# A transformer layer with routed experts on one core: the first chunk of the last mix on VectorE, the last chunk in two half banks

## The chip, the cores and the metric

The kernel runs on one core of a Trainium2 chip. The metric is the device time of one execution in microseconds (us). The engines are TensorE (PE, with its weight loads shown apart as PEld), VectorE (DVE), ScalarE (ACT), GpSimd (POOL) and SyncE (SP, which here only issues DMAs). ACT issues some DMAs too. Each engine works through its own list of instructions in order, and engines wait for one another on semaphores. PE writes to PSUM, which has eight banks of 512 fp32 columns here.

## The reference

An input of 2048 tokens with 128 features goes through linear attention, a feed-forward part and layer norms, and then through a mixture of eight experts, of which each token uses two. Only the last lines matter here:

```python
mult, sel = _sparse_mixer_routing(logits)      # two weights and two experts for each token
w = jnp.sum(mult[:, :, None] * (sel[:, :, None] == jnp.arange(E)[None, None, :]), axis=1)
h = jax.nn.silu(jnp.einsum('th,ehf->etf', x, w1)) * jnp.einsum('th,ehf->etf', x, w3)
out = jnp.einsum('etf,efh,te->th', h, w2, w)
...
x = _layernorm(x + _L0_ffn_ref(x, ...), axis=-1)
```

For each token the result is the layer norm, without scale and shift, of its `x` plus the two expert results, each times its weight.

## The kernel before, in words

The experts' results are written row by row to `routed_results` in HBM. The last stage starts when the last of these rows have landed. It treats the 2048 tokens as `NT` = 16 tiles of 128 tokens, in `CH` = 4 chunks of `TC` = 4 tiles. A tile is 128 partitions by 128 fp32 features.

1. SP (L456) and ACT (L625) load the two expert results of every token back from HBM into `yab`, SP the first results (k = 0) and ACT the second (k = 1), chunk by chunk, 256 KB each. Both loads of chunk c count up the semaphore `y_in[c]`.
2. DVE computes the two weights `mult` of each token, and `spread` (L1395) makes of each weight column a diagonal matrix `diag`: 32 of them, two for each tile.
3. PE runs some matmuls that only keep it busy (`keep_warm`, L648), copies the rows `x2` of each chunk into a bank by a matmul with the identity (L982), and then adds the two products `diag` times `yab` of each tile (L988). The trace counts each fp32 matmul as two passes, so a chunk of eight matmuls has 16. Each chunk has a bank of its own, (0, 5, 1, 6). After a chunk PE counts up `mix_psum`.
4. DVE takes the moments of each tile out of the bank (`bn_stats` L1437, `bn_aggr` L1440) and counts up `fmv_ready`. ACT takes the root of the variance (`last_deviation`, L630, counts up `fsd_ready`). DVE makes of it the reciprocal `frstd` and the shift `fshift` (`last_scale`, L1429 and L1430). The scale of chunk c - 1 stands behind the moments of chunk c, and ACT takes the root of chunk c + 1 before it normalises chunk c.
5. ACT normalises the chunks 0 to 2 from the bank into `fin` (L638), four instructions each. DVE normalises chunk 3 (L1447). SP stores each chunk of `fin` (L462) when it is complete, waiting for `out_ready` of ACT three times and for `rest_ready` of DVE once, and then waits for all stores.

The order of each engine's work is the order in which the code is written; nothing plans it.

Of the kernel before, what the change touches and what calls it, by code (L numbers as in the profile page):

```python
# [8 lines left out]
ALU = mybir.AluOpType  # L9
ACT = mybir.ActivationFunctionType  # L10
AX = mybir.AxisListType

P = 128
T = 2048
D = 128
# [3 lines left out]
TOPK = 2  # L19
FC = F // P  # L20
NT = T // P
CH = 4
TC = NT // CH
# [100 lines left out]
def build(nc, a, const, iconst, out):  # L124
# [3 lines left out]
    with ctx:  # L128
# [9 lines left out]
        ident = cst[:, C_ID:C_ID + P]  # L138
# [4 lines left out]
        rows = sb("rows", [P, NT, TOPK, ROW])  # L143
# [7 lines left out]
        fsd, frstd, fshift = sb("fsd", [P, NT]), sb("frstd", [P, NT]), sb("fshift", [P, NT])  # L151
# [29 lines left out]
        mult = sb("mult", [P, NT, TOPK])  # L181
# [51 lines left out]
        diag = sb("diag", [P, NT, TOPK, P])  # L233
        yab = sb("yab", [P, TOPK, NT, D])
        fin = sb("fin", [P, NT, D])

        bank = [ctx.enter_context(nc.psum_tensor(f"bank{i}", [P, CW], F32)) for i in range(8)]
# [15 lines left out]
        s = {n: sem(n) for n in names}  # L253
# [102 lines left out]
        def pair_b(h):  # L356
            return bank[6 - 5 * h]

        def mix_bank(c):
            return bank[(0, 5, 1, 6)[c]]  # L360

        def mixed(n):
            return mix_bank(n // TC)[:, n % TC * P:(n % TC + 1) * P]

        def x2_chunk(c):
            return rows[:, c * TC:(c + 1) * TC, 0, 0:D]
# [5 lines left out]
        def _(sp):  # L372
# [81 lines left out]
                sp.wait_ge(ys_out[u], 16 * len(range(u, TILES, UNROLL)))  # L454
            for c in range(CH):
                sp.dma_start(yab_chunk(c, 0), y_chunk(c, 0)).then_inc(y_in[c], 16)  # L456
            for c in range(CH):
                if c + 1 < CH:
                    sp.wait_ge(s["out_ready"], c + 1)
                else:  # L460
                    sp.wait_ge(s["rest_ready"], 1)
                sp.dma_start(chunk(out_h, c), chunk(fin, c)).then_inc(s["stored"], 16)  # L462
            sp.wait_ge(s["stored"], 16 * CH)


        @block.scalar
        def _(act):
# [166 lines left out]
            for c in range(CH - 1):  # L634
                last_deviation(c + 1)
                act.wait_ge(s["fshift_ready"], c + 1)
                for n in range(c * TC, (c + 1) * TC):
                    ins = nc.scalar.activation(fin[:, n, :], mixed(n), ACT.Identity, bias=fshift[:, n:n + 1],  # L638
                                               scale=frstd[:, n:n + 1])
                ins.then_inc(s["out_ready"], 1)  # L640


        @block.tensor
        def _(pe):
# [6 lines left out]
            for stage, c in PE_KEYS:  # L651
# [23 lines left out]
                else:  # L675
# [4 lines left out]
                    for j in range(TC):  # L680
                        n = c * TC + j
# [296 lines left out]
            pe.wait_ge(s["sil_done"], SINGLES)  # L978
            pe.wait_ge(s["hid_ready"], SINGLES)
            keep_warm(4, 16)  # L980
            for c in range(CH):
                nc.tensor.matmul(mix_bank(c)[:, :], ident, x2_chunk(c), start=True, stop=False)  # L982
            for c in range(CH):
                pe.wait_ge(s["mult_ready"], TC * (c + 1))
                pe.wait_ge(y_in[c], 16 * TOPK)
                for j in range(TC):
                    for k in range(TOPK):
                        mm = nc.tensor.matmul(mixed(c * TC + j), diag[:, c * TC + j, k, :], yab[:, k, c * TC + j, :],  # L988
                                              start=False, stop=(j == TC - 1 and k == TOPK - 1))
                mm.then_inc(s["mix_psum"], 1)  # L990


        @block.gpsimd
# [46 lines left out]
        def _(dve):  # L1040
            step_ = [0]

            def link(ins):

                step_[0] += 1
                ins.then_inc(s["dve_step"], 1)
                dve.wait_ge(s["dve_step"], step_[0])
# [344 lines left out]
            def spread(n):  # L1392

                for k in range(TOPK):
                    ins = nc.vector.tensor_scalar(diag[:, n, k, :], ident, mult[:, n, k:k + 1], None, ALU.mult)  # L1395
                ins.then_inc(s["mult_ready"], 1)
# [22 lines left out]
            v_out(SINGLES - 2)  # L1419
            v_out(SINGLES - 1)  # L1420
            multipliers()
            for n in range(NT):
                spread(n)


            def last_scale(c):
                n0, n1 = c * TC, (c + 1) * TC
                dve.wait_ge(s["fsd_ready"], c + 1)
                link(nc.vector.reciprocal(frstd[:, n0:n1], fsd[:, n0:n1]))  # L1429
                nc.vector.scalar_tensor_tensor(fshift[:, n0:n1], fmv[:, n0:n1, 0], -1.0, frstd[:, n0:n1], ALU.mult,  # L1430
                                               ALU.mult).then_inc(s["fshift_ready"], 1)

            for c in range(CH):
                n0, n1 = c * TC, (c + 1) * TC
                dve.wait_ge(s["mix_psum"], c + 1)
                for n in range(n0, n1):
                    ins = nc.vector.bn_stats(fstats[:, n, :], mixed(n))  # L1437
                link(ins)
                for n in range(n0, n1):
                    ins = nc.vector.bn_aggr(fmv[:, n, :], fstats[:, n, :])  # L1440
                ins.then_inc(s["fmv_ready"], 1)
                if c >= 1:
                    last_scale(c - 1)
            last_scale(CH - 1)
            dve.wait_ge(s["fshift_ready"], CH)
            for n in range(NT - TC, NT):
                ins = nc.vector.tensor_scalar(fin[:, n, :], mixed(n), frstd[:, n:n + 1], fshift[:, n:n + 1], ALU.mult,  # L1447
                                              ALU.add)
            ins.then_inc(s["rest_ready"], 1)
# [44 lines left out]
```

## Time and profile before

| what | value |
|---|---|
| three timed runs | 241.14, 241.79, 241.71 us; median 241.71 |
| the profiled execution's own time | 240.16 us |
| span of the profiled execution, first to last instruction | 238.4 us |
| mean granted TensorE clock | 0.979 |
| busy: PE / PEld / DVE / ACT / POOL | 87% / 76% / 58% / 46% / 36% of the span |
| PE's 64 passes of the last mix | 224.06 to 231.44 us |
| last normalisation of DVE | ends at 234.84 us |

Positions in the trace are microseconds from the span's start. The shares are means over the whole program; the last stage, in which the change lies, takes only the last 20 us, so it is read from its own rows. The granted clock is 1.00 where TensorE runs at 2.4 GHz and 0.50 where it runs at 1.2 GHz.

### The profile page before, as it was taken

What the parts mean: (1) busy time and instruction counts of PE and PEld (TensorE: products, weight loads), DVE (VectorE), ACT (ScalarE), POOL (GpSimd) and SP (SyncE); (2) the same over time, 40 slices, a digit from 0 to 9 for tenths busy, and PEclk for the clock granted to TensorE, in tenths of its full rate; (3) what the DMA queues carried; (4) which work ended last, traced back from release to release, by engine and by line L of the source; (5) the groups of instructions that cost most, each with busy time, mean ns of one, the idle gap of its engine ahead of it and who ended that gap; (6) DMA issues with size and microseconds to landing.
All of it is one profiled execution on the core that took longest, in us unless ns stands there. A gap on an engine that the chain in (4) does not pass through costs nothing.

```text
span 238.4 us, 4673 instructions
## 1 busy us (share of the span) xinstructions
PE 206.5 (87%) x1450; PEld 180.3 (76%) x1450; DVE 137.3 (58%) x507; ACT 108.6 (46%) x219; POOL 84.6 (36%) x92
## 2 busy tenths in 40 slices
PE   0789998999989979798983999989999899989780
PEld 0577697596858779586873999989999798878580
DVE  4066979956693879457951344744343433438583
ACT  2137767767686452753431322323332225462053
POOL 8090800000017673576771333343433334333000
PEclk9999999999999997999998899999999999999997
DMA  5989940000001111411979376657694521001913
GB/s 124 244 298 386 389 123 0 3 1 0 3 0 57 46 46 55 102 47 46 176 160 364 138 283 226 233 200 258 233 346 167 181 72 33 22 25 48 317 59 141
DMA packets 28743, 33.67 MB, mean 141 GB/s; under 512 B 3200, under 2 KB 18560, under 8 KB 28720
## 3 DMA queue, kind: packets, MB, share of 16 engines
q1 hardware_dynamic: 25040, 27.18, 35.4%
q0 software_dynamic: 2528, 4.96, 7.1%
q10 hardware_dynamic: 1152, 1.25, 1.5%
q8 instruction: 13, 0.21, 0.4%
q14 instruction: 10, 0.08, 0.1%
HBM read 13.52 MB, written 7.27 MB: 87 GB/s over the span
## 4 chain that ended last, share of the span: by engine, by line
PE 52%; DMA 16%; DVE 11%; issue 7%; POOL 4%; ACT 4%; SPq 3%; ACTq 1%; DVEq 0%; POOLq 0%
PE bank L889 6%; PE bank L817 5%; DMA routed_results<-xbo,xs 5%; PE bank L878 4%; PE bank L775 3%; DMA bq<-in_L_attn_bq 3%; DMA xs<-routed_rows 3%; PE bank L795 3%; PE bank L988 3%; PE bank L796 3%; PE bank L797 3%; POOL routed_rows L1019 2%; DMA routed_rows<-rows,dest 2%; PE bank L667 2%; PE bank L708 2%
## 5 line engine op out<-in xcount | busy, mean ns | idle before, releaser
L1026 POOL DMA_INDIRECT routed_results<-xbo,xs x39 | 37.7, 968 | 62.8 <-DVE xbo L1295 36.3
L1019 POOL DMA_INDIRECT routed_rows<-rows,dest x32 | 31.3, 977 | 56.8 <-DVE dest L1362 48.0
L795 PE MATMUL bank<-pair_high,staged 128*128 128x256 f32 x96 | 28.9, 301 | 0.4 <-issue 0.4
L796 PE MATMUL bank<-pair_low,staged 128*128 128x256 f32 x96 | 27.6, 288 | 0.0
L797 PE MATMUL bank<-pair_high,staged 128*128 128x256 f32 x96 | 27.6, 287 | 0.0
L1289 DVE TENSOR_TENSOR pair_hidden<-pair_sigmoid,bank 128x512 f32<-128x512 f32 x24 | 16.5, 687 | 16.2 <-PE bank L797 16.1
L817 PE MATMUL bank<-ew,pair_hidden 128*128 x192 | 23.4, 275 | 0.0
L817 PEld LDWEIGHTS bank<-ew,pair_hidden 128*128 128x128 f32 x192 | 22.6, 192 | 0.1
L536 ACT ACTIVATE pair_sigmoid<-bank 128x512 f32<-128x512 f32 x24 | 14.3, 597 | 16.1 <-PE bank L797 16.1
L795 PEld LDWEIGHTS bank<-pair_high,staged 128*128 128x128 f32 x96 | 18.8, 196 | 0.6 <-issue 0.6
L796 PEld LDWEIGHTS bank<-pair_low,staged 128*128 128x128 f32 x96 | 18.9, 197 | 0.0
L797 PEld LDWEIGHTS bank<-pair_high,staged 128*128 128x128 f32 x96 | 18.9, 196 | 0.0
L532 ACT CAST pair_high<-bank 128x256 fp32r<-128x256 f32 x12 | 4.5, 372 | 30.0 <-PE bank L787 30.0
L775 PE MATMUL bank<-ew,xbo 128*128 x120 | 16.7, 284 | 1.0 <-DVE xbo L1279 0.6
L889 PE MATMUL bank<-w,hT 128*128 128x128 f32 x128 | 16.9, 275 | 0.0
L775 PEld LDWEIGHTS bank<-ew,xbo 128*128 128x128 f32 x120 | 15.3, 196 | 2.1 <-issue 1.7
L522 ACT ACTIVATE qT<-bank 128x512 f32<-128x512 f32 x15 | 9.0, 597 | 15.3 <-PE bank L710 13.9
L889 PEld LDWEIGHTS bank<-w,hT 128*128 128x128 f32 x128 | 15.6, 192 | 0.0
L878 PE MATMUL bank<-x1T,w 128*128 128x512 f32 x32 | 15.6, 604 | 0.0
L648 PE MATMUL bank<-cst 128*128 128x128 f32 x94 | 13.6, 299 | 1.3 <-DVE xs_low L1266 1.3
L708 PE MATMUL bank<-ew_parts,xs_high 128*128 x30 | 13.8, 460 | 0.9 <-issue 0.8
L648 PEld LDWEIGHTS bank<-cst 128*128 128x128 f32 x94 | 12.6, 212 | 1.9 <-DVE xs_low L1266 1.4
(219 smaller groups left out, 436.1 us busy)
## 6 DMA issues: line engine op xcount, KB each, us to landing
staged<-ew_parts SPq DMA_DIRECT2D x24, 512.0 KB, 3.7
ew<-in_L_ffn_w SPq DMA_DIRECT2D x4, 1024.0 KB, 8.8
xs<-routed_rows SPq DMA_DIRECT2D x12, 130.0 KB, 2.8
routed_rows<-fill SPq DMA_DIRECT2D x8, 130.0 KB, 4.7
x<-in_L_attn_x SPq DMA_DIRECT2D x4, 256.0 KB, 7.2
yab<-routed_results SPq DMA_DIRECT2D x4, 256.0 KB, 5.4
yab<-routed_results ACTq DMA_DIRECT2D x4, 256.0 KB, 6.4
out<-fin SPq DMA_DIRECT2D x4, 256.0 KB, 2.5
```

The source lines that it names most:

```text
L648: nc.tensor.matmul(bank[b][:, 0:P], ident, ident, start=True, stop=True)
L708: nc.tensor.matmul(acc, xh, wh, start=start, stop=False)
L775: mm = nc.tensor.matmul(out_rows, hidT[:, b, f * P:(f + 1) * P], ew2[:, bass.ds(wcol + f * D, D)], start=(f == 0), stop=(f == FC - 1))
L795: nc.tensor.matmul(out, wh, pxh[:, k % 2, :], start=True, stop=False)
L796: nc.tensor.matmul(out, wh, pxl[:, k % 2, :], start=False, stop=False)
L797: mm = nc.tensor.matmul(out, wl, pxh[:, k % 2, :], start=False, stop=True)
L817: mm = nc.tensor.matmul(bank[7][:, t * P:(t + 1) * P], phid[:, k % 2, o:o + P], ew2[:, bass.ds(wcol + f * D, D)], start=(f == 0), stop=(f ...
L878: nc.tensor.matmul(bank[5 + f % 2][:, :], w1[:, f * P:(f + 1) * P], x1T[:, c, :], start=True, stop=True).then_inc(s["h_psum"], 1)
L889: mm = nc.tensor.matmul(r2(j), hT[:, f, j * P:(j + 1) * P], w2[:, f, :], start=False, stop=(f == FC - 1))
L1019: nc.gpsimd.indirect_dma_start(xs_dram[:, :], bass.IndirectOffsetOnAxis(dest[:, n, k:k + 1], 0), rows[:, n, k, :], None).then_inc(routed[c ...
L1026: nc.gpsimd.indirect_dma_start(y_dram[:, :], bass.IndirectOffsetOnAxis(xs[:, u, D:D + 1].bitcast(I32), 0), ys[:, u % YS, :], None).then_in ...
L1289: nc.vector.tensor_tensor(phid[:, k % 2, h * CW:(h + 1) * CW], psil[:, h, :], pair_b(h)[:, :], ALU.mult).then_inc(s["phid_ready"], 1)
```

## The change

Chunk 0 no longer goes through PE. DVE waits for `y_in[0]` and computes `fin` = `yab[0]` * `mult[0]` + `x2` for its four tiles and then adds `yab[1]` * `mult[1]`, eight `scalar_tensor_tensor` in SBUF. The moments and ACT's normalisation of chunk 0 read and write `fin` in place. `spread` is made for the tiles 4 to 15 only. Chunk 3 is mixed in two halves of two tiles, in banks 1 and 6, each with its own `mix_psum`. ACT normalises the first half and issues its store itself; DVE normalises the second half, which SP stores. The core of the diff:

```diff
+        def half_of(n):
+            return bank[1 + 5 * (n % TC // 2)]
         def mixed(n):
-            return mix_bank(n // TC)[:, n % TC * P:(n % TC + 1) * P]
+            if n < TC:
+                return fin[:, n, :]
+            if n < NT - TC:
+                return bank[0 if n < 2 * TC else 5][:, n % TC * P:(n % TC + 1) * P]
+            return half_of(n)[:, n % 2 * P:(n % 2 + 1) * P]
+        def last_half(t, h):
+            return t[:, NT - TC + 2 * h:NT - TC + 2 * h + 2, :]
...
+            sp.wait_ge(s["rest_ready"], 1)
+            sp.dma_start(last_half(out_h, 1), last_half(fin, 1)).then_inc(s["stored"], 16)
+            sp.wait_ge(s["stored"], 16 * (CH + 1))
...
+            act.wait_ge(s["fshift_ready"], CH)
+            for n in range(NT - TC, NT - TC + 2):
+                ins = nc.scalar.activation(fin[:, n, :], mixed(n), ACT.Identity, bias=fshift[:, n:n + 1],
+                                           scale=frstd[:, n:n + 1])
+            ins.then_inc(s["out_ready"], 1)
+            act.wait_ge(s["out_ready"], CH)
+            act.dma_start(last_half(out_h, 0), last_half(fin, 0)).then_inc(s["stored"], 16)
...
-            for c in range(CH):
-                nc.tensor.matmul(mix_bank(c)[:, :], ident, x2_chunk(c), start=True, stop=False)
-            for c in range(CH):
-                pe.wait_ge(s["mult_ready"], TC * (c + 1))
+            nc.tensor.matmul(bank[0][:, :], ident, x2_chunk(1), start=True, stop=False)
+            nc.tensor.matmul(bank[5][:, :], ident, x2_chunk(2), start=True, stop=False)
+            for h in range(2):
+                nc.tensor.matmul(half_of(2 * h)[:, 0:2 * P], ident, last_half(rows[:, :, 0, 0:D], h), start=True, stop=False)
+            for c in range(1, CH):
+                pe.wait_ge(s["mult_ready"], TC * c)
                 pe.wait_ge(y_in[c], 16 * TOPK)
...
-            for n in range(NT):
+            for n in range(TC, NT):
                 spread(n)
+            dve.wait_ge(y_in[0], 16 * TOPK)
+            for n in range(TC):
+                ins = nc.vector.scalar_tensor_tensor(fin[:, n, :], yab[:, 0, n, :], mult[:, n, 0:1], rows[:, n, 0, 0:D],
+                                                     ALU.mult, ALU.add)
+            link(ins)
+            for n in range(TC):
+                ins = nc.vector.scalar_tensor_tensor(fin[:, n, :], yab[:, 1, n, :], mult[:, n, 1:2], fin[:, n, :],
+                                                     ALU.mult, ALU.add)
+            link(ins)
...
+            last_moments(0, TC).then_inc(s["fmv_ready"], 1)
+            for c in range(1, CH - 1):
+                dve.wait_ge(s["mix_psum"], c)
+                last_moments(c * TC, (c + 1) * TC).then_inc(s["fmv_ready"], 1)
+                last_scale(c - 1)
+            dve.wait_ge(s["mix_psum"], CH - 1)
+            last_moments(NT - TC, NT - TC + 2)
+            last_scale(CH - 2)
+            dve.wait_ge(s["mix_psum"], CH)
+            last_moments(NT - TC + 2, NT).then_inc(s["fmv_ready"], 1)
             last_scale(CH - 1)
             dve.wait_ge(s["fshift_ready"], CH)
-            for n in range(NT - TC, NT):
+            for n in range(NT - TC + 2, NT):
                 ins = nc.vector.tensor_scalar(fin[:, n, :], mixed(n), frstd[:, n:n + 1], fshift[:, n:n + 1], ALU.mult,
```

`link` makes DVE wait for its own last instruction.

PE's list before, from the copies of `x2` to the end of the program; each row is one instruction or several alike, and in brackets stand the semaphores that it waits for:

```order
L982 MATMUL bank0<-rows,cst 128x512
L982 MATMUL bank5<-rows,cst 128x512
L982 MATMUL bank1<-rows,cst 128x512
L982 MATMUL bank6<-rows,cst 128x512
L988 MATMUL bank0<-yab,diag 128x128 [waits y_in0,mult_ready]
L988 MATMUL bank0<-yab,diag 128x128 x7
L988 MATMUL bank5<-yab,diag 128x128 [waits y_in1,mult_ready]
L988 MATMUL bank5<-yab,diag 128x128 x7
L988 MATMUL bank1<-yab,diag 128x128 [waits y_in2,mult_ready]
L988 MATMUL bank1<-yab,diag 128x128 x7
L988 MATMUL bank6<-yab,diag 128x128 [waits y_in3,mult_ready]
L988 MATMUL bank6<-yab,diag 128x128 x7
```

The same place of PE's list in the changed program:

```order
L995 MATMUL bank0<-rows,cst 128x512
L996 MATMUL bank5<-rows,cst 128x512
L998 MATMUL bank1<-rows,cst 128x256
L998 MATMUL bank6<-rows,cst 128x256
L1006 MATMUL bank0<-yab,diag 128x128 [waits y_in1,mult_ready]
L1006 MATMUL bank0<-yab,diag 128x128 x7
L1006 MATMUL bank5<-yab,diag 128x128 [waits y_in2,mult_ready]
L1006 MATMUL bank5<-yab,diag 128x128 x7
L1006 MATMUL bank1<-yab,diag 128x128 [waits y_in3,mult_ready]
L1006 MATMUL bank1<-yab,diag 128x128 x3
L1006 MATMUL bank6<-yab,diag 128x128 x4
```

Eight matmuls and 512 of the copied columns are gone, and the first mix of PE now waits for `y_in[1]`.

ACT's list before, from its second root to the end:

```order
L638 ACTIVATE fin<-bank0,fshift,frstd 128x128 [waits fshift_ready]
L638 ACTIVATE fin<-bank0,fshift,frstd 128x128 x3
L630 ACTIVATE fsd<-fmv 128x4 [waits fmv_ready]
L638 ACTIVATE fin<-bank5,fshift,frstd 128x128 [waits fshift_ready]
L638 ACTIVATE fin<-bank5,fshift,frstd 128x128 x3
L630 ACTIVATE fsd<-fmv 128x4 [waits fmv_ready]
L638 ACTIVATE fin<-bank1,fshift,frstd 128x128 [waits fshift_ready]
L638 ACTIVATE fin<-bank1,fshift,frstd 128x128 x3
```

The same place of ACT's list in the changed program:

```order
L645 ACTIVATE fin<-fin,fshift,frstd 128x128 [waits fshift_ready]
L645 ACTIVATE fin<-fin,fshift,frstd 128x128 x3
L637 ACTIVATE fsd<-fmv 128x4 [waits fmv_ready]
L645 ACTIVATE fin<-bank0,fshift,frstd 128x128 [waits fshift_ready]
L645 ACTIVATE fin<-bank0,fshift,frstd 128x128 x3
L637 ACTIVATE fsd<-fmv 128x4 [waits fmv_ready]
L645 ACTIVATE fin<-bank5,fshift,frstd 128x128 [waits fshift_ready]
L645 ACTIVATE fin<-bank5,fshift,frstd 128x128 x3
L650 ACTIVATE fin<-bank1,fshift,frstd 128x128 [waits fshift_ready]
L650 ACTIVATE fin<-bank1,fshift,frstd 128x128
L654 DMA out<-fin 128x256 [waits out_ready]
```

ACT has two tiles and a store more at its end, and its first four tiles now come out of SBUF.

## Rows read from the trace of the kernel before

**Rows 1.** Chain of waits, last 20 us: start us, us, what.

```profile
218.97 4.96 DMA yab<-routed_results
...
224.06 7.40 PE bank L988 x64
...
231.49 0.90 DVE fstats L1437 x4
```

**Rows 2.** Timeline, ACT's issues of `yab`, chunks 1 and 2: start us, us.

```profile
219.35 0.46 ACTq L625 DMA_DIRECT2D yab<-routed_results  x1
...
219.84 0.45 ACTq L625 DMA_DIRECT2D yab<-routed_results  x1
```

**Rows 3.** DMA issues, the same two: KB, us from issue to landing.

```profile
yab<-routed_results ACTq DMA_DIRECT2D x1, 256.0 KB, 5.8
...
yab<-routed_results ACTq DMA_DIRECT2D x1, 256.0 KB, 7.0
```

**Rows 4.** Timeline of DVE, last stage: start us, us, line, operation, idle before.

```profile
226.12 0.89 DVE L1437 BATCH_NORM_STATS2 fstats<-bank 128x6 f32<-128x128 f32 x4 [2.78 <-PE bank L988]
227.05 0.38 DVE L1440 BATCH_NORM_AGGREGATE fmv<-fstats 128x2 f32<-128x6 f32 x4
...
227.91 0.89 DVE L1437 BATCH_NORM_STATS2 fstats<-bank 128x6 f32<-128x128 f32 x4 [0.48 <-PE bank L988]
...
229.31 0.16 DVE L1430 SCALAR_TENSOR_TENSOR fshift<-fmv,frstd 128x4 f32<-128x4 f32 x1
...
233.47 1.37 DVE L1447 TENSOR_SCALAR fin<-bank,frstd,fshift 128x128 f32<-128x128 f32 x4
```

**Rows 5.** Timeline of ACT: last stage, and a normalisation out of SBUF.

```profile
229.51 1.50 ACT L638 ACTIVATE fin<-bank,fshift,frstd 128x128 f32<-128x128 f32 x4
...
231.29 1.50 ACT L638 ACTIVATE fin<-bank,fshift,frstd 128x128 f32<-128x128 f32 x4
...
72.18 1.65 ACT L577 ACTIVATE rows<-rows,shift,rstd 128x128 f32<-128x128 f32 x4 [0.44 <-DVE shift L1126]
```

**Rows 6.** Timeline of PE: the copies, and matmuls at 89 us.

```profile
218.86 3.60 PE L982 MATMUL bank<-rows,cst 128*128 128x512 f32 x8
...
89.12 2.91 PE L648 MATMUL bank<-cst 128*128 128x128 f32 x12
```

**Rows 7.** Groups of DVE instructions: busy us, mean ns of one, idle before.

```profile
L1395 DVE TENSOR_SCALAR diag<-cst,mult 128x128 f32<-128x128 f32 x32 | 6.4, 285 | 0.0
...
L1096 DVE SCALAR_TENSOR_TENSOR kvb<-bv_b,gsum,bank 128x128 f32<-128x128 f32 x1 | 0.3, 334 | 0.0
```

**Rows 8.** Timeline, SP's issues of the last two stores: start us, us.

```profile
234.61 0.33 SPq L462 DMA_DIRECT2D out<-fin  x1
...
234.99 0.43 SPq L462 DMA_DIRECT2D out<-fin  x1
```

**Rows 9.** DMA issues, the same two stores: KB, us to landing.

```profile
out<-fin SPq DMA_DIRECT2D x1, 256.0 KB, 2.5
...
out<-fin SPq DMA_DIRECT2D x1, 256.0 KB, 3.0
```

**Rows 10.** Stretches: length, busy PE PEld DVE ACT POOL, granted clock, DMA, GB/s.

```profile
124.20:128.70 4.50, 0.00 (x0) 0.00 (x0) 0.00 (x0) 0.00 (x0) 1.42 (x2) 1.00 0.97 341
128.75:129.25 0.50, 0.49 (x4) 0.46 (x5) 0.00 (x0) 0.04 (x1) 0.00 (x0) 1.00 1.04 389
129.50:132.75 3.25, 3.25 (x17) 3.25 (x16) 0.71 (x2) 1.17 (x3) 0.96 (x1) 0.50 0.70 244
133.00:136.00 3.00, 3.00 (x28) 3.00 (x28) 1.45 (x4) 0.97 (x2) 0.88 (x1) 1.00 0.51 197
...
224.10:228.00 3.90, 3.90 (x35) 3.90 (x36) 1.36 (x9) 0.21 (x1) 0.00 (x0) 1.00 0.72 272
...
231.50:235.00 3.50, 0.00 (x0) 0.00 (x0) 3.18 (x16) 3.01 (x9) 0.00 (x0) 1.00 0.39 150
235.30:238.40 3.10, 0.00 (x0) 0.00 (x0) 0.00 (x0) 0.00 (x0) 0.00 (x0) 0.50 0.49 169
```

More of the change, by code:

```diff
@@ L357, in pair_b @@
             return bank[6 - 5 * h]
-        def mix_bank(c):
-            return bank[(0, 5, 1, 6)[c]]
+        def half_of(n):
+            return bank[1 + 5 * (n % TC // 2)]
         def mixed(n):
-            return mix_bank(n // TC)[:, n % TC * P:(n % TC + 1) * P]
+            if n < TC:
[5 more added lines that the diff above has]
+            return t[:, NT - TC + 2 * h:NT - TC + 2 * h + 2, :]
         def x2_chunk(c):
@@ L456, in _ @@
                 sp.dma_start(yab_chunk(c, 0), y_chunk(c, 0)).then_inc(y_in[c], 16)
-            for c in range(CH):
[L458 to L461, printed above, removed]
+            for c in range(CH - 1):
+                sp.wait_ge(s["out_ready"], c + 1)
                 sp.dma_start(chunk(out_h, c), chunk(fin, c)).then_inc(s["stored"], 16)
-            sp.wait_ge(s["stored"], 16 * CH)
+            sp.wait_ge(s["rest_ready"], 1)
+            sp.dma_start(last_half(out_h, 1), last_half(fin, 1)).then_inc(s["stored"], 16)
+            sp.wait_ge(s["stored"], 16 * (CH + 1))
         @block.scalar
@@ L980, in _ @@
             keep_warm(4, 16)
-            for c in range(CH):
-                nc.tensor.matmul(mix_bank(c)[:, :], ident, x2_chunk(c), start=True, stop=False)
-            for c in range(CH):
-                pe.wait_ge(s["mult_ready"], TC * (c + 1))
+            nc.tensor.matmul(bank[0][:, :], ident, x2_chunk(1), start=True, stop=False)
[4 more added lines that the diff above has]
+                pe.wait_ge(s["mult_ready"], TC * c)
                 pe.wait_ge(y_in[c], 16 * TOPK)
                 for j in range(TC):
+                    n = c * TC + j
+                    ends = j == TC - 1 or (j == 1 and c == CH - 1)
                     for k in range(TOPK):
-                        mm = nc.tensor.matmul(mixed(c * TC + j), diag[:, c * TC + j, k, :], yab[:, k, c * TC + j, :],
-                                              start=False, stop=(j == TC - 1 and k == TOPK - 1))
-                mm.then_inc(s["mix_psum"], 1)
+                        mm = nc.tensor.matmul(mixed(n), diag[:, n, k, :], yab[:, k, n, :],
+                                              start=False, stop=(ends and k == TOPK - 1))
+                    if ends:
+                        mm.then_inc(s["mix_psum"], 1)
         @block.gpsimd
@@ L1431, in last_scale, with last_moments @@
                                                ALU.mult).then_inc(s["fshift_ready"], 1)
-            for c in range(CH):
-                n0, n1 = c * TC, (c + 1) * TC
-                dve.wait_ge(s["mix_psum"], c + 1)
+            def last_moments(n0, n1):
                 for n in range(n0, n1):
@@ L1440, in _ @@
                     ins = nc.vector.bn_aggr(fmv[:, n, :], fstats[:, n, :])
-                ins.then_inc(s["fmv_ready"], 1)
-                if c >= 1:
-                    last_scale(c - 1)
+                return ins
+            last_moments(0, TC).then_inc(s["fmv_ready"], 1)
[8 more added lines that the diff above has]
+            last_moments(NT - TC + 2, NT).then_inc(s["fmv_ready"], 1)
             last_scale(CH - 1)
             dve.wait_ge(s["fshift_ready"], CH)
-            for n in range(NT - TC, NT):
+            for n in range(NT - TC + 2, NT):
                 ins = nc.vector.tensor_scalar(fin[:, n, :], mixed(n), frstd[:, n:n + 1], fshift[:, n:n + 1], ALU.mult,
```

## Prediction

> **What bounds the kernel now.** I read the chain of waits first, then the loads of `yab`, the three engines of the last stage one by one, and last the granted clock. The chain shows that everything in question lies in the last 20 us: the load of `yab` runs until 223.93, PE then works without a pause until 231.46, and from there DVE alone carries the last chunk to the end [rows 1]. So a change in this stage is worth what it takes off one of three things: the wait for `yab`, PE's 64 passes, or the tail behind them.
>
> PE is the pace maker. Its first chunk starts at 224.06 and DVE takes it up at 226.12, 2.06 us later; the last is taken up at 231.49 [rows 1, 4]. Three chunks lie between, so one costs (231.49 - 226.12) / 3 = 1.79 us, and 0.27 us pass from PE's end to DVE's start. ACT is as full: its first four normalisations start at 229.51, the next four at 231.29 [rows 5], so a chunk costs 1.78 us there, the root of the next chunk included. DVE needs 1.56 us for a chunk (227.91 to the end of its shift at 229.47) and then waits for PE [rows 4].
>
> **The base sum, with TensorE's clock left at 1.00.**
>
> PE: the copies of `x2` into the banks lose a quarter of their columns, 3.60 x 3/4 = 2.70 us, and end at 218.86 + 2.70 = 221.56 [rows 6]. The first mix is now chunk 1, which waits for `y_in[1]`. ACT's load of chunk 1 is issued at 219.35 and lands 5.8 us later, at 225.15 [rows 2, 3]; with the 0.13 us that PE needed before (the load's end at 218.97 + 4.96 = 223.93, PE at 224.06 [rows 1]) PE starts at 225.28. So of the 1.79 us that leave PE, 1.22 go to a later start, and PE's end comes only 0.57 us earlier. Chunk 1 is ready for DVE at 225.28 + 2.06 = 227.34, chunk 2 at 229.13, the two halves of chunk 3 at 230.02 and 230.92. Chunk 2's load lands at 219.84 + 7.0 = 226.84 [rows 2, 3], 0.2 us before PE wants it.
>
> DVE: 8 of 32 diagonals go, but DVE idled until 226.12 anyway, so that is worth nothing. Added are eight products of 128x128 from SBUF with a scalar per row. No such operation stands in the trace. From below: a diagonal, 6.4 / 32 = 0.20 us at DVE's own pace; from above: 1.37 / 4 = 0.34, the normalisation out of PSUM with two scalars per row [rows 4, 7]. The nearest row is the one `scalar_tensor_tensor` of this size with such a scalar, 0.334 us alone [rows 7]; in a row, instructions overlap by 0.085 (a diagonal lasts 0.285 and costs 0.20), so I take 0.25 each and 0.33 for the last of each four: 2.2 us with the gaps. From 223.97 that ends at 226.2, and the moments (226.12 to 227.43 before, 1.31 us [rows 4]) at 227.55. Chunk 1's moments therefore begin at 227.58 instead of 227.34: the mix hides, but for a quarter of a microsecond, in the wait for PE.
>
> ACT: it may start chunk 0 when DVE has the moments of chunk 1 and the shift of chunk 0. Before, this came 1.60 us after those moments began (227.91 to 229.51 [rows 4, 5]); now 227.58 + 1.60 = 229.18, only 0.33 us earlier. From there ACT has no pause: chunk 0, now out of SBUF, 1.65 instead of 1.50 [rows 5], with the root 1.93; chunk 1 1.78; then four tiles of chunk 2 and two of chunk 3, 6 x 0.375 = 2.25. That is 5.96 us, to 235.14. DVE normalises its two tiles meanwhile, 0.7 us, and SP stores them behind chunk 2, off the path. So **the last engine is now ACT at 235.14, where it was DVE at 234.84** (233.47 + 1.37 [rows 4]): the last chunk's halving is taken back by the two tiles that ACT got.
>
> Stores: before, the last issue came at 234.99 and landed 3.0 us later at 237.99, 0.41 before the span's end; the store before it landed 2.5 us after 234.61, at 237.11 [rows 8, 9]. So 256 KB cost 0.88 behind one another, and half of it 0.44. The new last store carries 128 KB from 235.2: at best 2.5 - 0.44 = 2.06 us, at worst 2.5; I take 2.3. End 235.2 + 2.3 + 0.41 = 237.9, that is **-0.5 us**, between -0.7 and -0.3 by the store alone, -0.7 and +0.1 by the product alone.
>
> **What the shorter PE work does to the clock.** PE now stands still from 221.56 to 225.28, 3.7 us, where it stood still for 1.6 (222.46 to 224.06). The profile shows what this core's clock does in such gaps [rows 10]. With a gap of 4.5 us from 124.2, the grant was still 1.00 when PE began again and fell to 0.50 some 0.7 us into the work; it stayed there until 132.75 and was back at 1.00 by 133.0. After the last matmul at 231.46 it was 1.00 to 235.0 and 0.50 from 235.3. After the 1.6 us gap of this stage it stayed 1.00. 3.7 us is far nearer to the gaps that lost the clock than to the one that kept it. At 1.2 GHz (0.50) a pass of 128 columns takes 2.91 / 12 = 0.24 us [rows 6], at 2.4 GHz (1.00) 1.79 / 16 = 0.11, so a chunk at the lower level takes twice as long, 3.58 us.
>
> The Trainium skill, TensorE: Matmul & The Clock Gate, section "HAM oscillation", describes the same: a wait for a DMA between two bursts of matmuls lets the clock drop, and the next burst starts cold. The trace agrees (0.50 granted from 129.5); by this rule the result is the first case below, without it the base sum.
>
> If all of chunk 1 runs at 0.50, it is ready at 225.28 + 3.58 + 0.27 = 229.13; DVE's moments start there and no longer at 227.58, and ACT at 230.76. ACT's 5.96 us follow unshortened (chunk 2 and both halves come early enough even if the clock comes back only at 228.6), to 236.7, the store to 239.45: +1.05 us. If the clock falls only 0.7 us after the start, as at 129.5, 0.7 us of chunk 1 are still fast, and the cost is 0.7 less: +0.35. Falls ahead of the start cost the whole, so I take +0.8.
>
> **Rivals.**
> *A, forecast: the clock falls.* +0.35 to +1.05, taken +0.8. For it: [rows 10]. Against it: the gap is 0.8 us shorter than the one at 124.2. 0.56.
> *B: the clock holds, and ACT is the bound.* -0.5. For it: 1.6 us did no harm, and at 235.0, 3.5 us behind the last matmul, the grant was still 1.00. 0.25.
> *C: the other side, faster.* The clock holds and a product costs 0.20: the mix is over at 225.7 and its moments at 227.1, so that PE's 227.34 decides again; ACT starts at 228.95 and ends at 234.9, and with a store of 2.06 us the end is 237.4, -1.0. It decides once product and store together end 0.22 us earlier than in the base sum, and the overlapped paces in [rows 7] and the half store don't exclude that. 0.14.
> *D: the clock falls and doesn't come back in this stage.* Three chunks at 3.58 put the last half at 236.3; two tiles' moments, root and normalisation (half of the 3.35 us from 231.49 to 234.84, and the root) add 2.0, the store 2.85: +2.8. Against it: the clock came back at 133.0 under steady work. 0.05.
>
> **How the numbers follow.** The profiled execution took 240.16 us, 1.55 below the median of the three timed runs, 241.71; I add the difference to the median. A gives 241.71 + 0.8 = 242.5, B 241.2, C 240.7, D 244.5. 0.3% is 0.72 us, about what a measurement here can tell from no change. A is the likeliest and gives the predicted time; its own range is 242.0 to 242.8, and about 0.4 of its 0.56 lie above +0.72. B is all "same". So slower 0.40 + 0.05 = 0.45, same 0.16 + 0.25 = 0.41, faster 0.14. The range that leaves out about 2 in 10 goes from 240.9 (most of C out) to 243.4 (D out).
>
> **What would show it.** In the changed profile: PE's mixing starts near 225.3 with the grant falling to 0.50 near it, and 16 passes of chunk 1 last 3 to 3.6 us; the products take 0.25 us each; ACT runs without a pause from its first normalisation to the last store, about 6 us. The forecast is wrong if the grant stays at 1.00 over the gap (then B or C, told apart by the products' pace), if chunk 1's load lands earlier than 225.1, or if ACT's six last tiles don't end the chain.

## The result and the profile after

| | before | after |
|---|---|---|
| median of the timed executions (22 each) | 241.75 us | 243.1 us |
| ratio after to before, 95% interval | | 1.0078 [1.0051, 1.0105] |
| span of the profiled execution | 238.4 us | 243.4 us |
| first load of `yab` issued by SP, position in the span | 218.95 | 222.06 |
| **last stage**: from that issue to the end of the span | 19.45 us | 21.34 us |

The change costs about 1.9 us (0.0078 x 241.75), between 1.2 and 2.5, by this ratio, which leaves out executions more than 1.5% above the fastest of their kernel; the medians of all 22 lie 1.35 us apart. The two profiled spans differ by more, 5.0 us, but 3.11 us of it lie ahead of the last stage, where the code is the same (in the profiles whose code up to there is this one, the first load of `yab` was issued anywhere from 218.6 to 222.6 us). So below the **length of the last stage** is compared, and every position in it is counted from the first load that SP issues.

The timeline of after, last stage (start us, us, engine, line, operation; in brackets idle time and what ended it), which answers to [rows 4, 5, 6]:

```profile
223.69 1.03 PE L998 MATMUL bank<-rows,cst 128*128 128x256 f32 x4
228.17 8.18 PE L1006 MATMUL bank<-yab,diag 128*128 128x128 f32 x48 [3.46 <-DMA yab<-routed_results]
...
226.81 1.14 DVE L1446 SCALAR_TENSOR_TENSOR fin<-yab,mult,rows 128x128 f32<-128x128 f32 x4 [1.92 <-DMA yab<-routed_results]
227.98 1.14 DVE L1450 SCALAR_TENSOR_TENSOR fin<-yab,mult,fin 128x128 f32<-128x128 f32 x4
...
231.96 0.89 DVE L1464 BATCH_NORM_STATS2 fstats<-bank 128x6 f32<-128x128 f32 x4 [1.52 <-PE bank L1006]
...
234.61 0.89 DVE L1464 BATCH_NORM_STATS2 fstats<-bank 128x6 f32<-128x128 f32 x4 [1.09 <-PE bank L1006]
...
233.56 1.65 ACT L645 ACTIVATE fin<-fin,fshift,frstd 128x128 f32<-128x128 f32 x4
235.94 0.20 ACT L637 ACTIVATE fsd<-fmv 128x4 f32<-128x4 f32 x1 [0.74 <-DVE fmv L1467]
236.21 1.50 ACT L645 ACTIVATE fin<-bank,fshift,frstd 128x128 f32<-128x128 f32 x4
...
239.32 0.81 ACT L650 ACTIVATE fin<-bank,fshift,frstd 128x128 f32<-128x128 f32 x2
240.17 0.34 ACTq L654 DMA_DIRECT2D out<-fin  x1
```

The same stretch of after with the granted clock (start:end, length, busy time of PE, PEld, DVE, ACT, POOL, then the clock), which answers to [rows 10]:

```profile
225.00:226.50 1.50, 0.00 (x0) 0.00 (x0) 0.00 (x0) 0.00 (x0) 0.00 (x0) 1.00 0.96 326
226.50:227.00 0.50, 0.00 (x0) 0.00 (x0) 0.19 (x1) 0.00 (x0) 0.00 (x0) 0.78 0.99 328
227.00:233.50 6.50, 5.33 (x25) 5.36 (x26) 4.81 (x26) 0.41 (x2) 0.00 (x0) 0.50 0.46 173
233.50:234.00 0.50, 0.50 (x6) 0.50 (x6) 0.02 (x1) 0.45 (x2) 0.00 (x0) 0.89 0.00 0
234.00:236.00 2.00, 2.00 (x21) 2.00 (x20) 1.33 (x9) 1.26 (x5) 0.00 (x0) 1.00 0.00 0
```

The reader sees the whole chain here. PE stands still for 3.46 us. In the middle of that gap, about 1.4 us before the mix starts, the clock falls to 0.50, and it stays there for 6.8 us: PE's 25 passes take 5.33 us there, where 21 take 2.00 us at 1.00. Chunk 1 reaches DVE at 231.96, 3.79 us after PE's start instead of 2.06 [rows 1, 4], and chunk 2 is late too, at 234.61. Therefore ACT, which should run without a pause, waits 0.74 us for the moments of chunk 2.

The last stores of after, by size (KB, us from issue to landing), which answer to [rows 9]:

```profile
out<-fin SPq DMA_DIRECT2D x2, 256.0 KB, 2.5
out<-fin SPq DMA_DIRECT2D x1, 128.0 KB, 2.8
out<-fin ACTq DMA_DIRECT2D x1, 128.0 KB, 2.8
```

A half takes longer than a whole chunk does on the median (2.5), and only 0.2 us less than the last whole chunk of before, which was issued as close behind another store and took 3.0 [rows 8, 9].

### The profile page after: what moved, and what is told of

Same layout as the page of the kernel before. It is cut to its first block, busy times and chain, and to the rows that moved or that the text cites. A ratio compares the mean times of both kernels' runs of the same rounds, so it can differ in the third digit from the quotient of the medians.

```text
span 243.4 us, 4641 instructions
## 1 busy us (share of the span) xinstructions
PE 207.2 (85%) x1434; PEld 182.0 (75%) x1434; DVE 138.5 (57%) x505; ACT 109.4 (45%) x221; POOL 84.1 (35%) x92
## 4 chain that ended last, share of the span: by engine, by line
PE 50%; DMA 16%; DVE 11%; issue 7%; SPq 5%; POOL 4%; ACT 4%; ACTq 0%; POOLq 0%; DVEq 0%
PE bank L903 6%; DMA routed_results<-xbo,xs 4%; PE bank L831 4%; DMA xs<-routed_rows 4%; PE bank L892 4%; PE bank L789 3%; DMA x<-in_L_attn_x 3%; SPq L422 3%; PE bank L1006 3%; PE bank L809 3%; POOL routed_rows L1038 2%; PE bank L811 2%; PE bank L810 2%; DMA yab<-routed_results 2%; DMA routed_rows<-rows,dest 2%
## 5 line engine op out<-in xcount | busy, mean ns | idle before, releaser
L903 PEld LDWEIGHTS bank<-w,hT 128*128 128x128 f32 x128 | 15.6, 192 | 0.0
L892 PE MATMUL bank<-x1T,w 128*128 128x512 f32 x32 | 15.6, 604 | 0.0
```

The lines of the kernel that those rows point to most:

```text
L892: nc.tensor.matmul(bank[5 + f % 2][:, :], w1[:, f * P:(f + 1) * P], x1T[:, c, :], start=True, stop=True).then_inc(s["h_psum"], 1)
L903: mm = nc.tensor.matmul(r2(j), hT[:, f, j * P:(j + 1) * P], w2[:, f, :], start=False, stop=(f == FC - 1))
```

## The experiments

The theory: the new gap of TensorE costs, through its clock; the rest of the change would be a small gain. The rivals: it is the work itself that costs, the mix on DVE, the split of the last chunk over two engines or its two stores.

**Filling the gap** (e1). Matmuls that write a free bank keep PE busy between the copies and the mix; everything else is the change.

```diff
+            keep_warm(4, 14)
             for c in range(1, CH):
```

> The changed kernel with 14 more matmuls on PE that only keep it busy, between the copies of x2 and the wait for chunk 1 (14 x 0.224 = 3.1 us of the gap of 3.7). Theory (the clock): the grant stays at 1.00 through the mix, 48 passes take 5.4 us, and the stretch from the first load of yab to the span's end, 19.4 us before and 21.3 in the changed profile, falls to about 19.4 (the base sum's 235.2 for ACT's end, and the 2.8 us that the half stores took); time 1.9 us below the changed kernel, about equal to the kernel before (-0.5 to +0.3). Rival (ACT's two tiles and the split store cost it): the stretch stays above 20.5 us and the time 1 to 2 us above the kernel before, whatever the clock does.

Measured: median 240.96 us, ratio to before 0.9981 [0.9938, 1.0024], stage 18.74 us. Timeline of this kernel, PE and ACT:

```profile
221.66 3.29 PE L662 MATMUL bank<-cst 128*128 128x128 f32 x28
225.30 5.60 PE L1007 MATMUL bank<-yab,diag 128*128 128x128 f32 x48 [0.36 <-DMA yab<-routed_results]
...
229.04 1.65 ACT L645 ACTIVATE fin<-fin,fshift,frstd 128x128 f32<-128x128 f32 x4
...
233.85 0.82 ACT L650 ACTIVATE fin<-bank,fshift,frstd 128x128 f32<-128x128 f32 x2
```

The granted clock of this kernel, same columns as above:

```profile
225.30:231.00 5.70, 5.59 (x48) 5.40 (x48) 5.36 (x34) 2.37 (x8) 0.00 (x0) 1.00 0.32 122
```

The 48 passes last 5.60 us instead of 8.18, and ACT ends 15.51 us after the first load instead of 18.07. The stage is even 0.7 us shorter than before, below the 19.4 that was expected. The work of the change, put there whole, costs nothing that these runs can show; the gap does.

**The mix alone** (e2): chunk 0 on DVE, the last chunk whole in one bank, normalised by DVE and stored by SP, as before.

```diff
...
-            for h in range(2):
-                nc.tensor.matmul(half_of(2 * h)[:, 0:2 * P], ident, last_half(rows[:, :, 0, 0:D], h), start=True, stop=False)
+            nc.tensor.matmul(bank[1][:, :], ident, x2_chunk(3), start=True, stop=False)
...
```

> Only the first part of the change: chunk 0 mixed by DVE, chunk 3 whole in one bank, normalised by DVE and stored by SP as before. Theory (the clock): PE's gap is the same 3.7 us, so the grant falls to 0.50 and the stretch from the first load of yab to the end is 20.5 to 21.5 us, the time +1 to +2 us against the kernel before. Rival (the half banks cost it): the stretch is 19.4 or less and the time within 0.5 us of the kernel before.

Measured: 241.32 us, ratio 1.0059 [1.0014, 1.0105], stage 20.38 us, gap of PE 3.64 us. Granted clock:

```profile
224.90:225.95 1.05, 1.04 (x9) 1.05 (x10) 1.02 (x5) 0.00 (x0) 0.00 (x0) 1.00 1.05 406
226.10:229.25 3.15, 3.15 (x17) 3.15 (x16) 2.53 (x18) 0.41 (x2) 0.00 (x0) 0.50 0.13 47
229.50:232.10 2.60, 2.60 (x24) 2.44 (x22) 1.49 (x10) 1.77 (x6) 0.00 (x0) 1.00 0.11 43
```

The gap, the fall and the price are there without the split: the stage is 0.1 us shorter than expected and lies with the shorter ones of the whole change, 20.3 to 20.5 us (table below).

**The halves alone** (e3): chunk 0 stays on PE; only the last chunk is split.

```diff
...
-            for c in range(1, CH):
-                pe.wait_ge(s["mult_ready"], TC * c)
+            for c in range(CH):
+                pe.wait_ge(s["mult_ready"], TC * (c + 1))
...
```

> Only the second part of the change: chunk 0 stays with PE in a bank, chunk 3 in two half banks, normalised and stored by two engines. Theory (the clock): PE's gap is the 1.6 us of before, the grant stays at 1.00, and ACT's two more tiles (end 235.3 against DVE's 234.84) and the split store leave the stretch at 19.4 to 20.0 us and the time at 0 to +0.6 us. Rival (the half banks cost it): stretch 21 us, time +1.5 to +2.

Measured: 241.0 us, ratio 1.0011 [0.9974, 1.0049], stage 19.43 us. PE waits 1.46 us, and the clock holds over all 64 passes:

```profile
224.60:232.00 7.40, 7.35 (x64) 7.22 (x64) 4.41 (x30) 2.24 (x8) 0.00 (x0) 1.00 0.41 151
```

The split of the last chunk neither costs nor gains: 19.43 against 19.45 us.

**The gap without the change** (e4): the kernel before without its 16 warming matmuls.

```diff
-            keep_warm(4, 16)
```

> The kernel before without the 16 matmuls that only keep PE busy ahead of the copies; all of the mix as before, and it starts at the same moment, since it waits for the loads. PE's gap grows from 1.6 to 5.2 us. Theory (the clock): the grant falls to 0.50, the first chunk takes 3.6 us instead of 1.8 and perhaps the second too; the stretch grows from 19.4 to between 21 and 23 us, time +1.7 to +3.5 us. Rival (the clock is no matter here, it is the work moved to DVE and ACT): stretch 19.4, time unchanged.

Measured: 244.54 us, ratio 1.0156 [1.0103, 1.0208], stage 21.64 us, gap 5.13 us. Granted clock:

```profile
222.00:225.00 3.00, 0.00 (x0) 0.00 (x0) 3.00 (x17) 0.00 (x0) 0.00 (x0) 1.00 0.49 128
225.25:231.75 6.50, 4.72 (x22) 4.75 (x23) 2.00 (x11) 0.00 (x0) 0.00 (x0) 0.50 0.71 253
```

A gap alone, with nothing of the change, makes the stage 2.2 us longer. The time rose by more, 3.8 us (0.0156 x 240.59, between 2.5 and 5.0, from six executions), and what the rest is stays open. With these four the cause is settled, and the rivals fall. What stayed open was the size.

**Five more profiles of the changed kernel** (e5, e6, e13, e14, e15), with no edit.

> The changed kernel once more, nothing edited, for one more profile of it. The stage is measured from the first load of the mixed rows that SyncE issues to the end of the span: 19.45 us in the profile of before, 21.34 us in the first profile of after. Theory (the cost is the clock, and its size depends on when the clock falls): TensorE's gap of 3.4 to 3.7 us is there again, the clock falls to 0.50 somewhere between 3 us ahead of the restart and 2 us behind it; if it falls behind the restart the low stretch is about 3.4 us long and the stage 20.2 to 20.7 us, if ahead of it about 6.8 us long and the stage 21.0 to 21.6 us. Rival (the size lies in the stores and in the split, whatever the clock does): the stage is 21.0 to 21.6 us also where the clock falls late or not at all.

> The same kernel a third time, for the same question, since one profile shows only one moment at which the clock falls. Theory: as for the look before it, 20.2 to 20.7 us with a fall behind the restart, 21.0 to 21.6 us with a fall ahead of it, below 19.5 us if the clock holds. Rival: 21.0 to 21.6 us in each case.

> The changed kernel, nothing edited, a fourth profile of it. Theory (the size has two values, set by the moment of the fall against the restart of TensorE): a fall behind the restart gives a stage of 20.4 to 20.7 us (20.52 and 20.5 so far), a fall ahead of it one of 21.2 to 21.6 us (21.34 so far); the timed mean of +1.9 us asks for most of the falls to lie ahead. Rival (the fall always lies behind, the first profile was an accident, and the rest of the timed difference is made elsewhere in the program): 20.4 to 20.7 us here and in the next two.

> A fifth profile of the changed kernel. Theory: 20.4 to 20.7 us with a fall behind the restart, 21.2 to 21.6 us with one ahead of it, and at least one of this and its two neighbours ahead. Rival: behind in each.

> A sixth profile of the changed kernel. Theory: 20.4 to 20.7 us with a fall behind the restart, 21.2 to 21.6 us with one ahead of it, and at least one of this and its two neighbours ahead. Rival: behind in each.

Measured, with the first profile of after and the runs in which the clock held. "Fall" is the moment at which the grant drops, read from its mean over quarter microseconds, against PE's restart:

| profile | gap | fall against restart | time at 0.50 | ACT starts | ACT ends | ACT's end to span's end | stage |
|---|---|---|---|---|---|---|---|
| after | 3.46 | 1.4 before | 6.8 | 11.50 | 18.07 | 3.27 | 21.34 |
| e14 | 3.49 | 0.7 before | 6.8 | 11.54 | 18.43 | 3.24 | 21.67 |
| e15 | 3.64 | 0.3 before | 3.4 | 11.43 | 17.15 | 3.24 | 20.39 |
| e6 | 3.52 | 0.2 behind | 3.4 | 11.34 | 17.19 | 3.31 | 20.50 |
| e5 | 3.56 | 1.0 behind | 3.4 | 10.70 | 17.23 | 3.29 | 20.52 |
| e13 | 3.36 | 1.4 behind | 3.4 | 10.16 | 17.02 | 3.27 | 20.29 |
| e1, clock held | 0.36 | | | 9.88 | 15.51 | 3.23 | 18.74 |

The granted clock of e13, the latest fall:

```profile
227.45:228.75 1.30, 1.30 (x12) 1.30 (x13) 1.27 (x6) 0.00 (x0) 0.00 (x0) 1.00 1.04 402
228.85:232.10 3.25, 3.25 (x18) 3.25 (x17) 2.15 (x16) 0.94 (x4) 0.00 (x0) 0.50 0.11 35
```

And of e14, the longest stage:

```profile
226.00:227.25 1.25, 0.00 (x0) 0.00 (x0) 0.53 (x3) 0.00 (x0) 0.00 (x0) 1.00 0.97 336
227.40:234.00 6.60, 5.92 (x28) 5.95 (x29) 4.34 (x24) 0.94 (x4) 0.00 (x0) 0.50 0.37 140
```

In these six profiles the price has two values: the low stretch lasts 3.4 us, and the stage 20.3 to 20.5 us, or it lasts 6.8 us, and the stage 21.3 to 21.7 us. My dividing line, ahead of the restart or behind it, was not exact: e15 fell 0.3 us ahead and still had the short stretch, so its 20.39 us missed the expectation for a fall ahead. e13 and e14 lie 0.1 us outside the ranges expected for them. The rival that the fall always lies behind fell with e14. Within the short ones the moment hardly matters. Where the clock falls late, chunk 1 is early and ACT starts at 10.16 us, but the same 3.4 us then lie on chunk 2. The ACT rows of e13:

```profile
231.57 1.65 ACT L645 ACTIVATE fin<-fin,fshift,frstd 128x128 f32<-128x128 f32 x4
234.24 0.21 ACT L637 ACTIVATE fsd<-fmv 128x4 f32<-128x4 f32 x1 [1.02 <-DVE fmv L1467]
```

ACT waits 1.02 us in its second step and gives back what it had gained; its ends lie within 0.21 us of one another.

**A shorter gap** (e7 and e16): 6 fillers in place of 14.

```diff
+            keep_warm(4, 6)
             for c in range(1, CH):
```

> After with 6 filling matmuls in place of 14 between the copies and the mixing: TensorE then waits some 2.5 to 2.8 us for the mixed rows, longer than the 1.9 us of before and shorter than the 3.5 us of after. Theory (what costs is the idle stretch of TensorE, through the clock): if a wait of this length is survived by the clock, the mixing runs at 1.00 and the stage (from the first load that SyncE issues to the end) takes 18.6 to 18.9 us, a ratio of 0.997 to 1.000; if the clock falls the stage is 20 us or longer and the ratio 1.004 or more. Rival (the gain of the run with 14 fillers came from a later or different start of the mixing matmuls and not from the clock): the stage is near 20 us although the records show 1.00.

> The kernel with 6 fillers once more: a gap of 2.4 us, in which the clock fell 1.2 us behind the restart in its first profile (stage 20.68 us), while the timed ratio, 1.0026, lies between that of a held clock (0.998) and that of after (1.008). Theory (a gap of this length loses the clock in some executions and keeps it in others): either the clock holds and the stage is 18.6 to 19.0 us, or it falls behind the restart and the stage is 20.4 to 20.7 us. Rival (a fixed price between the two, whatever the clock): 19.3 to 20.0 us.

Measured: 242.38 us, ratio 1.0026 [0.9992, 1.0061]. The two profiles differ. In e7, with a gap of 2.38 us, the clock fell 1.2 us behind the restart and the stage took 20.68 us:

```profile
228.60:229.75 1.15, 1.15 (x10) 1.15 (x11) 1.12 (x5) 0.00 (x0) 0.00 (x0) 1.00 1.07 413
229.90:233.00 3.10, 3.10 (x16) 3.10 (x16) 2.24 (x16) 0.48 (x3) 0.00 (x0) 0.50 0.10 34
```

In e16, with 2.11 us, it held, and the stage took 18.78 us:

```profile
227.70:233.20 5.50, 5.48 (x48) 5.43 (x48) 5.16 (x33) 2.13 (x8) 0.00 (x0) 1.00 0.33 123
```

So one kernel has both outcomes 1.9 us apart, and a timed ratio between them; the rival's fixed price between the two (19.3 to 20.0 us) fell.

**The longest gap** (e12): after without its 16 warming matmuls.

```diff
-            keep_warm(4, 16)
```

> After without its 16 warming matmuls ahead of the copies, so that TensorE's gap before the mix grows from 3.5 to some 5.4 us and the clock has fallen well before the mix begins. Nothing else moves: the copies end 1.9 us earlier, and nothing waits for them but the mix. Theory (the size of the loss is set by how much of the mix runs at 0.50, and a fall ahead of the restart gives the long stretch of some 6.8 us): chunk 1 and about half of chunk 2 run at 0.50, ScalarE waits for chunk 2, the stage is 21.0 to 21.6 us and the ratio 1.008 to 1.013, at or above that of after. Rival (the 21.3 us of the first profile of after was an accident of that run, and after costs 20.5 us whenever the clock falls): the stage is 20.3 to 20.7 us here too.

Measured: 242.12 us, ratio 1.0085 [1.0043, 1.0128], stage 21.59 us. The gap came out at 7.15 us, not 5.4: sixteen warming matmuls are 32 passes of 0.117 us, and I had counted 16. Granted clock:

```profile
217.00:219.25 2.25, 0.00 (x1) 0.00 (x0) 2.25 (x13) 0.00 (x0) 0.00 (x0) 1.00 0.22 61
219.75:229.50 9.75, 5.35 (x25) 5.38 (x26) 6.02 (x32) 0.41 (x2) 0.00 (x0) 0.50 0.57 200
```

The clock falls long before the restart at 224.15; PE does 25 passes at 0.50, as in after, and the stage is as long as there with the long stretch (21.34 and 21.67). A gap twice as long costs no more.

**A second gap** (e8, and e11 without the change): 18 fillers ahead of the wait for the first pair of rows, at about 125 us, the gap of [rows 10] that the prediction drew on. In e8 they stand beside the 14 of e1, in e11 in the kernel before.

```diff
                     pe.wait_ge(s["xsl_ready"], EARLY)
+                    keep_warm(4, 18)
                 pe.wait_ge(xs_in[u], pair_loads(k) * 16)
```

> After with 14 fillers in the last stage and 18 more ahead of the wait for the first pair of rows, where TensorE is idle for 4.1 to 4.3 us at about 125 us of the span in every profile so far and the clock lies at 0.50 for 3.4 us (fall behind the restart) or 6.8 us (fall ahead of it). Theory (a gap of TensorE costs through the clock wherever work of TensorE follows that the end hangs on): the gap shrinks to 1.9 to 2.2 us, the clock stays at 1.00 from 120 to 140 us, and the kernel is 1.0 to 2.0 us faster than the run with 14 fillers alone, a ratio to before of 0.990 to 0.995. Rival (behind that gap the pairs wait for their weights and for the vector engine, so the slow stretch there is hidden): the clock stays at 1.00 and the time stays that of the run with 14 fillers alone, a ratio of 0.997 to 0.999.

> The kernel before with the 18 fillers ahead of the wait for the first pair of rows, and nothing of the change. Theory (the two gaps cost independently of one another, and the price of a clock lost at 1.2 GHz for some 3.4 to 6.8 us with TensorE busy behind it is 1.0 to 2.0 us): the clock stays at 1.00 from 120 to 140 us, the last stage stays 19.4 to 19.5 us, and the ratio is 0.992 to 0.996, about 0.003 to 0.005 above that of the kernel with both fillers. Rival (the gain of that kernel came from the last stage of another chip or from chance): 0.998 to 1.002.

Measured: e8 239.78 us, ratio 0.9899 [0.9855, 0.9943]; e11 239.1 us, ratio 0.9926 [0.9893, 0.9959], its last stage 19.44 us, that of before. The gap, 4.6 us in the profile of before, shrank to 0.44 and 0.21 us, more than I had worked out, for the same two passes a matmul. The clock of e8 and of e11 there:

```profile
129.50:136.00 6.50, 6.50 (x54) 6.31 (x55) 2.62 (x6) 2.60 (x6) 1.93 (x2) 1.00 0.70 248
```

```profile
127.60:136.00 8.40, 8.32 (x70) 8.13 (x71) 3.31 (x7) 3.02 (x6) 1.93 (x2) 1.00 0.79 281
```

Behind this gap too the end hangs on TensorE: closing it gives 0.7% (1.8 us) in the kernel before.

**What each part is worth with the clock held** (e9, e10), both fillers in place. e9 is e8 with one store of the last chunk by SP:

```diff
+            sp.wait_ge(s["out_ready"], CH)
             sp.wait_ge(s["rest_ready"], 1)
-            sp.dma_start(last_half(out_h, 1), last_half(fin, 1)).then_inc(s["stored"], 16)
-            sp.wait_ge(s["stored"], 16 * (CH + 1))
+            sp.dma_start(chunk(out_h, CH - 1), chunk(fin, CH - 1)).then_inc(s["stored"], 16)
+            sp.wait_ge(s["stored"], 16 * CH)
...
-            act.wait_ge(s["out_ready"], CH)
-            act.dma_start(last_half(out_h, 0), last_half(fin, 0)).then_inc(s["stored"], 16)
```

> The kernel with both fillers (14 in the last stage, 18 ahead of the first pair), but the last chunk leaves in one store of 256 KB that SyncE issues when ScalarE and the vector engine have both finished, in place of two of 128 KB from two queues. In all profiles so far the halves land 2.8 to 2.9 us after their issue and the chunk stores 2.5 to 2.6 us on the mean; I had put the half at 2.3. Theory (halving the last store buys nothing): the store lands at most 3.0 us after its issue, as the last one of before, and the stage stays 18.7 to 19.0 us, the ratio 0.987 to 0.993. Rival (half the bytes do land earlier, and 2.8 us is what contention with the chunk stores ahead adds): the one store takes 3.2 us or more and the stage is 19.1 us or longer, 0.3 us above the two halves.

e10 is the mix alone of e2, with both fillers:

```diff
+                    keep_warm(4, 18)
...
+            keep_warm(4, 14)
```

> Only the mix of the first chunk on the vector engine (the last chunk whole, normalised by the vector engine, stored once), with both fillers. It tells what each part of the change is worth while the clock holds. Theory (the earlier start of the normalisations is worth 0.6 to 0.7 us, the split of the last chunk nothing, since ScalarE gets two tiles more and becomes the last): the stage is 18.7 to 19.0 us, as with the split (18.74 and 18.87), and the ratio to before 0.987 to 0.993. Rival (the split carries the gain): the stage is 19.3 to 19.5 us, that of before.

Measured: e9 238.18 us, ratio 0.9838 [0.9778, 0.9898], stage 18.41 us; e10 239.23 us, ratio 0.9899 [0.9846, 0.9952], stage 18.67 us. The last two stores of e9 by SP, their issues, and then the landing of the last:

```profile
232.46 0.33 SPq L467 DMA_DIRECT2D out<-fin  x1
233.16 0.33 SPq L470 DMA_DIRECT2D out<-fin  x1
```

```profile
out<-fin SPq DMA_DIRECT2D x1, 256.0 KB, 2.6
```

One store of twice the bytes, issued 0.70 us behind the store ahead, lands sooner after its issue than either half (2.6 against 2.8), and from ACT's end (233.14) to the span's end 3.06 us pass, where the halves take 3.23 to 3.31. But the last whole chunk of before, issued 0.38 us behind the store ahead, took 3.0 [rows 8, 9]. How close a store follows another may count for more than its bytes; no run changes that distance alone. e9 also came out better than expected, in the stage and in the ratio.

By its one profile, e10 puts the mix on DVE at 0.8 us while the clock holds (18.67 against 19.45). The timed runs don't show this gain: e10 and e11, which has the same filler and no mix on DVE, have medians of 239.23 and 239.1 us, and the intervals of their ratios overlap. The split with one store is worth at most another quarter of a microsecond, hardly more than what three profiles of the whole change with a held clock differ by (18.74, 18.78 and 18.87). e9 was the fastest kernel of the study, at 238.18 us against 241.13 of before beside it.

## Why the prediction was right or wrong

**The cause was right.** TensorE's gap became 3.36 to 3.64 us (3.7 forecast) and PE began 6.0 to 6.3 us after the first load (6.33 forecast). The clock fell in six profiles of six and came back within the stage, so B (it holds) and D (it doesn't come back) did not occur. Where the clock was held by fillers, the stage came to 0.6 to 0.7 us below before, between B's -0.5 and C's -1.0. The rule of the Trainium skill, TensorE: Matmul & The Clock Gate, section "HAM oscillation", that a wait for a DMA between two bursts lets the clock drop and the next burst starts cold, agrees on the fall (0.50 in all six); but in three of the six the burst began at 1.00 and lost it 0.2 to 1.4 us later.

**The size was wrong**: +0.8 forecast, +1.9 timed, +1.34 as the mean of the six profiles (20.79 - 19.45). The term that was mis-sized above all is the price of the fall. The forecast has 1.3 us for it, from the base sum's -0.5 to +0.8. The runs show 2.0 us on the mean, from 18.80 with a held clock (mean of e1, e8 and e16) to 20.79: 1.5 to 1.7 us for a short stretch, 2.5 to 2.9 for a long one. Term by term:

1. *Chunk 1 at 0.50, ready 3.85 us after PE's start.* Right where the clock fell well ahead: 3.79 in the first profile of after and in e14; 3.53 in e15.
2. *"chunk 2 and both halves come early enough even if the clock comes back only at 228.6".* This step failed. I let the low level end with chunk 1. It lasted 3.4 us from wherever it began, or 6.8 us, and in four of the six it reached chunk 2, for which ACT then waited: its chain took 6.53 to 6.89 us in after, e5, e13 and e14, where I had 5.96 without a pause. ACT's end lay at 18.07 and 18.43 us in the long ones, against 17.77 for the worst case of the forecast.
3. *"the cost is 0.7 less: +0.35"* for a late fall. Failed for the same reason: the latest fall, e13, cost +0.84, only 0.1 to 0.2 less than the two nearest the restart, e15 and e6.
4. *The store of a half, "I take 2.3", between 2.06 and 2.5.* It took 2.8, outside both ends, and from ACT's end to the span's end 3.24 to 3.31 us passed where the forecast had 2.75: 0.5 us in every profile. I had taken the 0.88 us between the landings of the last two stores of before for what 256 KB cost, and halved it [rows 8, 9]. But 0.38 us of that is only the later issue, and the half follows another store as closely as the last of these two did, which took 3.0 and not 2.5. Measured against this one, half the bytes save 0.2 us.
5. *ACT's chain in the base sum.* Without the fall ACT started at 9.8 to 9.9 us and ended at 15.5 to 15.6 (10.23 and 16.19 forecast). These 0.6 us of pessimism hid the store's 0.5, so the base sum came out near right (18.95 against 18.74 to 18.87) by luck, through two errors.
6. *The products on DVE.* 0.28 us each (0.25 taken), 2.31 us for the eight, within the bounds of 0.20 and 0.34. Where the clock fell they were hidden behind PE, as forecast.

Added up on the mean of the profiles, the base of ACT's chain is 0.6 us less than forecast, the fall 0.7 more and the store 0.5 more, which makes up the missing half microsecond. That ACT's mean end, 17.52 us, is just where the forecast had it at +0.8 is luck.

The medians, 1.35 us apart, agree with the mean of the profiles; the ratio's 1.9 us asks for more. With 20.4 us for a short and 21.5 for a long stretch, its interval of 1.2 to 2.5 us asks for about a quarter or more of the executions with a long one, and two of six had it. The granted clock on record for each timed execution gives an estimate. Its mean is 0.9645 in the 22 of after and 0.9725, 0.9730 and 0.9757 in the executions of before that were timed beside the experiments. The difference, 0.008 to 0.011 of 241 us at half the clock, is 3.9 to 5.4 us more at 0.50, between a short and a long stretch. So the clock was lost in the timed executions too; how often the stretch was long there, and what decides it, stays open.

A rival for the rest is the gap at 125 us, where the clock lay at 0.50 for 3.4 us in the profile of before and for 6.8 us in all six of after. The same estimate speaks against it: closing that gap in the kernel before (e11) raised the mean clock from 0.9730 to 0.9856, which is 6.0 us less at 0.50, so the timed executions of before mostly had the long stretch there too.

## What to carry to other kernels

Work taken from TensorE is worth nothing by itself if the engine then waits for a load: look at what the gap does to the granted clock, and count all of the low stretch that lies behind the restart, since a late fall only moves it to the next piece of work. Where a profile shows such a fall and TensorE's work behind it is what the end hangs on, matmuls that fill the wait bring the time back (0.7% for the gap at 125 us in the kernel before; 1.6%, between 1.0 and 2.2, with both gaps filled, the mix on DVE, the split and one store). Halving a last store saved little here (2.8 us against 3.0); price it from the store that ended the span, if the new one follows another as closely.

## What the runs showed of the hardware that was not expected

- The stretch at 0.50 had one of two lengths, 3.4 or 6.8 us, behind every gap of the last stage up to 5.13 us that lost the clock; at 7.15 us it was 10.2 us. The part ahead of the restart did not show in the stage: after (gap 3.46) and e12 (gap 7.15) both had 25 passes at 0.50, and stages of 21.34 and 21.59 us.
- A gap of 2.38 us lost the clock and one of 2.11 us kept it in the same kernel; 1.46 to 1.66 us kept it in each profile.
- A last half of 128 KB, issued 0.33 to 0.37 us behind another store, took 2.8 us from either queue in after. A last chunk of 256 KB took 3.0 us in before, issued 0.38 us behind another, and 2.6 us in e9, issued 0.70 us behind it.
